# Causal mask of a fused self-attention: a TensorE product replaced by an add on VectorE, the subtraction of the maximum moved to GpSimd

### Which function is being tuned?

```python
h, hd = (16, 16)
qkv = (x @ W_qkv + b_qkv).reshape(b, s, h, 3 * hd)        # x normalised; b = 16, s = 64
logits = jnp.einsum('bshd,bkhd->bhsk', q, k) / np.sqrt(hd)
mask = k_pos > q_pos
logits = jnp.where(mask[None, None, :, :], -jnp.inf, logits)
attn = jax.nn.softmax(logits, axis=-1)
out = jnp.einsum('bhsk,bkhd->bshd', attn, v).reshape(b, s, d)
return out @ W_out + b_out
```

### What was edited?

The mask is no longer multiplied in: `rep_id` and its product go away, and each group's score products start and stop by themselves. The constant `causal` is made correct for both halves of 64 rows. VectorE adds the mask on the way out of PSUM into `aprob` and takes the maximum from there; GpSimd (`less_max`) subtracts the maximum in place and signals ScalarE. VectorE's `residual(n + 2)` moves ahead of the two groups, and ScalarE's `evac_sq(n + 1)` moves between the two exponentials.

```diff
 def attn_scores(n):                                   # TensorE
...
-    mm(S[g][:, :], rep_id[:, :], causal[:, :, :], start=True, stop=False)
     for b in range(2):
         last = mm(S[g][64 * b:64 * b + 64, :], sqT[:, g, 64 * b:64 * b + 64], bdk[:, g, b, :, :],
-                  start=False, stop=True)
+                  start=True, stop=True)
 def attn_max(n, g):                                   # VectorE
...
-    link(v.reduce_max(amx[:, hs, :], grid, AX.X), amax_step, 4 * n + 2 * g + 1)
-    v.tensor_tensor(aprob[:, hs, :], grid, amx[:, hs, :].to_broadcast([P, 8, SQ]),
-                    ALU.subtract).then_inc(amax_step, 1)
+    link(v.tensor_tensor(aprob[:, hs, :], grid, causal[:, :, :], ALU.add), amax_step, 4 * n + 2 * g + 1)
+    v.reduce_max(amx[:, hs, :], aprob[:, hs, :], AX.X).then_inc(amax_step, 1)
 def attn_step(n, u, load, proj, post, ahead, second): # VectorE
...
+    if ahead:
+        residual(n + 2)
     attn_max(n, 0)
     attn_max(n, 1)
-    if ahead:
-        residual(n + 2)
 def attn_exp(n, g):                                   # ScalarE
-    act.wait_ge(amax_step, 4 * n + 2 * g + 2)
+    act.wait_ge(asub_set, 2 * n + g + 1)
 def attn_step(...):                                   # ScalarE
...
     attn_exp(n, 0)
+    if proj:
+        evac_sq(n + 1)
     attn_exp(n, 1)
-    if proj:
-        evac_sq(n + 1)
 # GpSimd, constants
     fill(causal[:, :, :], 0.0)
-    pick(causal[:, :, :], ALU.is_ge, 0, [[0, 8], [-1, SQ]], 1, MASKED)
-    fill(rep_id[:, :], 0.0)
-    pick(rep_id[:, :].rearrange("p (b q) -> p b q", b=2), ALU.not_equal, 0, [[0, 2], [-1, SQ]], 1, 1.0)
+    for b in range(2):
+        pick(causal[64 * b:64 * b + 64, :, :], ALU.is_ge, 0, [[0, 8], [-1, SQ]], 1, MASKED)
 # GpSimd
+def less_max(n, half):
+    pool.wait_ge(amax_step, 4 * n + 2 * half + 2)
+    hs = slice(8 * half, 8 * half + 8)
+    g.tensor_tensor(aprob[:, hs, :], aprob[:, hs, :], amx[:, hs, :].to_broadcast([P, 8, SQ]),
+                    ALU.subtract).then_inc(asub_set, 1)
 def attn_step(n, u, load, proj, post, ahead, second): # GpSimd
+    less_max(n, 0)
+    less_max(n, 1)
     if proj:
         block_keys_low(n + 1)
```

More of the change, by code:

```diff
@@ L38 @@
 W_ALL, WK_ALL, SW_ALL = 16 * 3, 16 * 4, 16 * 6
-ACONST, FCONST = 22, 1
+ACONST, FCONST = 21, 1
 def build(nc, t, h_dram, out):
@@ L140, in build @@
         causal = sb("causal", [P, 8, SQ], BF16)
-        rep_id = sb("rep_id", [P, P], BF16)
         x2, x2b = (arena[:, k, :].rearrange("p (n d) -> p n d", n=NT) for k in (3, 4))
@@ L233, in build @@
             "z1T_mm", "z1T_set", "qk_mm", "sqT_set", "bdk_set", "bdk_low_set", "av_mm", "av_set"))
+        asub_set = sem("asub_set")
         as_mm, amax_step, aexp_set, apT_mm, apT_set, apv_mm, ao_step = (sem(n) for n in (
@@ L1313, in attn_step @@
                 attn_exp(n, 0)
-                attn_exp(n, 1)
                 if proj:
                     evac_sq(n + 1)
+                attn_exp(n, 1)
                 evac_aprobT(n, 0)
```

### What does the profiler show before the change?

One profiled execution on the slowest core, in us unless ns is written; L12 is line 12 of the kernel. 1 busy time (PEld: TensorE's weight loads), 2 busy tenths in 40 slices (PEclk: granted clock), 3 DMA queues, 4 the chain that ended last, 5 costly groups with the idle time before them and its releaser, 6 DMA issues.

```text
span 375.7 us, 8421 instructions
## 1 busy us (share of the span) xinstructions
PE 317.5 (85%) x2858; PEld 266.8 (71%) x2867; DVE 270.5 (72%) x740; ACT 220.4 (59%) x435; POOL 174.7 (47%) x202
## 2 busy tenths in 40 slices
PE   5687999999999988899999984005799999999992
PEld 2676878888788865566667653003699999999992
DVE  3653778787787887889899755985577787686730
ACT  3054774775867857473544466300298889888760
POOL 1248664263372373444444300831528665866433
PEclk9688999999999999999999997555799999999998
DMA  7753065350410104910000010000638668766222
GB/s 246 235 164 113 3 141 163 125 139 3 140 28 0 30 2 133 333 42 22 23 28 28 29 39 33 0 0 1 180 130 232 169 203 282 215 171 211 33 30 28
DMA packets 27310, 38.74 MB, mean 103 GB/s; under 512 B 3728, under 2 KB 20624, under 8 KB 27280
## 3 DMA queue, kind: packets, MB, share of 16 engines
q1 hardware_dynamic: 24208, 34.15, 29.2%
q0 software_dynamic: 3072, 4.20, 5.9%
HBM read 34.12 MB, written 4.21 MB: 102 GB/s over the span
## 4 chain that ended last, share of the span: by engine, by line
PE 63%; DVE 14%; DMA 6%; ACT 5%; issue 4%; POOL 3%; SPq 2%; POOLq 1%; DVEq 0%; ACTq 0%
PE bank L750 4%; PE bank L735 4%; PE bank L751 4%; PE bank L752 4%; PE bank L578 4%; PE bank L737 4%; PE bank L736 4%; DMA shared<-in_ctxT 3%; PE bank L561 3%; PE bank L471 3%; DVE over L1052 3%; PE bank L483 3%; PE bank L460 3%; PE bank L437 2%; PE bank L397 2%
## 5 line engine op out<-in xcount | busy, mean ns | idle before, releaser
L1596 POOL DMA_INDIRECT out<-y,tok_out x16 | 29.6, 1850 | 39.6 <-ACT y L1373 37.5
L1121 DVE TENSOR_TENSOR hid_l<-bank,hid_h 128x512 fp32r<-128x512 f32 x32 | 22.1, 692 | 26.7 <-ACT bank L1395 26.7
L750 PE MATMUL bank<-w_h,hid_h 128*128 128x256 f32 x128 | 37.6, 294 | 0.3 <-DVE hid_l L1121 0.3
L735 PE MATMUL bank<-exT_h,w_h 128*128 128x256 f32 x128 | 37.4, 292 | 0.4 <-DVE exT_l L1114 0.4
L1394 ACT ACTIVATE hid_h<-bank,b 128x256 fp32r<-128x256 f32 x64 | 32.4, 506 | 8.4 <-PE bank L737 8.4
L736 PE MATMUL bank<-exT_l,w_h 128*128 128x256 f32 x128 | 36.7, 287 | 0.0
L737 PE MATMUL bank<-exT_h,w_l 128*128 128x256 f32 x128 | 36.7, 287 | 0.0
L751 PE MATMUL bank<-w_l,hid_h 128*128 128x256 f32 x128 | 36.2, 283 | 0.0
L752 PE MATMUL bank<-w_h,hid_l 128*128 128x256 f32 x128 | 36.1, 282 | 0.0
L1534 POOL TENSOR_TENSOR arena<-skT,head_rows 128x512 f32<-128x512 f32 x16 | 20.1, 1275 | 34.5 <-ACT sqT L1286 34.5
L1192 ACT ACTIVATE arena<-arena,nmx 128x256 f32<-128x256 f32 x64 | 29.1, 504 | 8.7 <-DVE nmx L845 8.5
(11 more groups left out here) (236 smaller groups left out, 969.3 us busy)
## 6 DMA issues: line engine op xcount, KB each, us to landing
shared<-in_w SPq DMA_DIRECT2D x16, 1024.0 KB, 8.8
shared<-in_ctx SPq DMA_DIRECT2D x8, 512.0 KB, 5.2
shared<-in_ctxT SPq DMA_DIRECT2D x8, 512.0 KB, 5.9
shared<-rstd_dram SPq DMA_DIRECT2D x8, 256.0 KB, 4.5
b<-in_b SPq DMA_DIRECT2D x8, 128.0 KB, 3.5
out<-x SPq DMA_DIRECT2D x8, 128.0 KB, 1.7
h_dram<-hh SPq DMA_DIRECT2D x8, 128.0 KB, 1.7
arena<-in_x SPq DMA_DIRECT2D x1, 768.0 KB, 9.4
```

The costliest lines, as they stand in the source:

```text
L735: mm(to, w1_h[u][:, c, cols], exT_h[:, c, :], start=(c == 0), stop=False)
L750: mm(to, hid_h[:, f, cols], w2_h[u][:, f, :], start=(f == 0), stop=False)
L1121: v.tensor_tensor(hid_l[:, fs, :], bank[k][:, :].rearrange("p (f n) -> p f n", f=2), hid_h[:, fs, :].bitcast(FP32), ALU.subtract).then_inc ...
L1596: g.indirect_dma_start(out[:, :], bass.IndirectOffsetOnAxis(ap=tok_out[u][q][:, :], axis=0), y[u][q][:, :], None, compute_op=ALU.add).then ...
```

### How long did it take before?

| | us |
|---|---|
| time, median of 3 runs | 378.85 (376.16 to 379.56) |
| profiled execution: its own time, its span | 377.86, 375.7 |
| TensorE, VectorE, ScalarE, GpSimd busy in the span | 317.5, 270.5, 220.4, 174.7 |
| same, in 195 to 205 us (self-attention) | 9.37, 9.17, 4.13, 4.40 of 10.00 |
| granted TensorE clock in 195 to 205 us | 1.00 |
| one steady step of self-attention | 9.92 |

### What happened to the run time?

New time over old: 1.0187, so slower.

The changed kernel takes 1.0187 times the time before (95% interval 1.0144 to 1.0231), 7.1 us more than 378.9. Two of its four executions ran at a lower granted clock, 0.900 against 0.925, took 392.35 and 393.08 us and are left out of the ratio, which rests on the other two, 384.63 and 385.82 us (their mean, 385.2, is 6.3 us above the median before). The profiled execution is the one of 385.82 us; its span is 383.9.

The account below looks back on a forecast made before the run. A closed loop of waits through VectorE, GpSimd and ScalarE was to set the step, 11.06 us for 9.92; six steps' 6.8 us and the last two's 0.8 on 378.85 gave about 386.5 us, 8 times in 10 between 381.5 and 391.

Parts of the forecast that it names:

- That the order on VectorE sets the step and grows it from 9.92 to 11.06: Self-attention loop: residual, first group, GpSimd, exponential, evacuation and block_keys close a loop of about 11.06 us, against 9.92 before.
- done with the second group 1.6 us before block_keys: VectorE in a self-attention step: finishes the second group's passes about 1.6 us earlier than block_keys, then stands idle.
- The subtraction at 1.27 us: GpSimd's new pass in the loop: 1.27 us, the time of its own 128x512 product.
- One exponential and the evacuation at 1.57: ScalarE's part of the loop, one exponential and the query evacuation up to block_keys: 1.57 us (190.24 to 191.81).
- Residual and the first group at 3.45: VectorE's z_ffn, z_attn, residual and first group's two passes: about 3.45 us, from 4.79 with the second group.
- Six steps at 1.14, 6.8 us: The six self-attention steps with the residual ahead each grow by 1.14 us, 6.8 us together.
- TensorE's saving turns into idle time: TensorE in self-attention: the two dropped mask products, about 0.64 us a step, bring only idle time.
- the prediction's other way out: Loop through GpSimd and ScalarE slack, TensorE sets the step: 5.1 us saved, 373.8 us; faster by over 1%: 0.08.
- The last two steps at 0.8 us in all: Last two self-attention steps, without the residual: the longer way through GpSimd costs about 0.8 us in all.
- The sum: Whole kernel: 378.85 + 7.6, about 386.5 us.

### Why was the prediction right, and where its terms missed?

**The main cause.** The changed kernel is slower because two things that it does now stand in one closed loop of waits: VectorE computes the residual of pair n+2 before it serves the scores, and the scores then go through a pass on GpSimd. The loop is: residual, mask and maximum of the first group, subtraction on GpSimd, exponential, evacuation of queries and keys, block_keys, the rest of VectorE's list with the statistics of pair n-1, and the next step's z_ffn. In the changed kernel's trace this relay has no gap over 0.2 us (up to block_keys) and takes 3.55 + 0.07 + 1.04 + 0.04 + 1.43 + 4.67 = 10.80 us, while VectorE's own list takes 9.65 (the step of the kernel before without the mask product), and VectorE idles 1.07 us a step before block_keys.

**Either of the two undone is enough in the steady steps.** With the residual alone put back behind the two groups the step takes 9.65 us, and self-attention 83.8 us in place of 89.0 (81.1 before the change). With GpSimd's subtraction left out and the residual still ahead, the step takes 9.69 us, and self-attention 81.0. The residual's 1.48 us and the pass with its hand-off of 1.1 us each fit into the room that is there, with the evacuation between the exponentials, as long as the other is not in it; the costs do not add up. The times agree in direction, not closely: 382.8 us (ratio 1.0136) and 380.5 us (1.0049), against 385.2 (1.0187). With the residual put back 4 us over the kernel before are left, of which 2.7 are seen in self-attention's trace, lost in the first step and the last. With that one call moved ahead in the kernel before, and nothing else changed, the step takes 11.01 us and the kernel 385.7 us (1.021): as much as the whole change, by a loop that there goes through the second group's subtraction on VectorE and the second exponential. The third part, the evacuation between the exponentials, works for the kernel: put back behind them, the step is 12.1 us and the time 396.5.

**Step by step.** *That the order on VectorE sets the step and grows it from 9.92 to 11.06:* right in kind; it is 10.80, and 11.20 in the step in which the hardware loop turns round (9.65 and 10.00 in the kernel before, so that extra is older than the change). VectorE, said to be done with the second group 1.6 us before block_keys, ended it 1.27 us before, of which 1.07 were idle. *The subtraction at 1.27 us,* taken from GpSimd's other 128x512 product: too long, it takes 1.04. The Trainium skill, GPSIMD Engine Reference, section 3.1, puts a two-input elementwise pass at about 2.6 cycles an element of GpSimd's 1.2 GHz; as an estimate by that page 512 elements are 1.11 us, between the measured 1.27 and 1.04 and nearer to the latter. *One exponential and the evacuation at 1.57:* 1.43. *Residual and the first group at 3.45:* 3.55. *Six steps at 1.14, 6.8 us:* measured 6.05, because the second step grew by only 0.28 us.

**TensorE's saving turns into idle time:** true in the four steps in the middle, which are the same to 0.02 us with the mask product put back into the changed kernel, but not in two others. With the product put back the chain of waits runs through TensorE's list there, and they are 0.68 and 0.55 us longer. The prediction gave the saving nothing anywhere. The whole kernel took 388.4 us with the product (1.0265), 3.2 us more than without it, of which these two steps explain 1.2; the rest is open. It was also worth little before: with the product left out of the kernel before, the time is 378.1 us, ratio 0.9969 (0.9945 to 0.9993). So the prediction's other way out, that TensorE sets the step and 5.1 us are saved, had no room even with a slack loop: VectorE's 9.65 us stand right behind.

**The last two steps at 0.8 us in all:** the worst sized term; it measured 1.84 us. The 7th step became 0.56 us shorter and the last 2.40 us longer. In the last step nothing hides the way through GpSimd: 1.13 us. The other 1.27 us are the clock: the waits left TensorE busy for 0.51 of 2.00 us, after which the granted clock went from 1.00 to 0.76 and 0.50, its lower level of 1.2 GHz, and the output projection took 1.92 us in place of 1.03. In the kernels with the mask product put back and with the residual put back the clock stayed at 1.00 there, and the step took 13.26 and 13.25 us in place of 14.53. This was not foreseen, and since the second of them pauses exactly as the changed kernel does, what makes the clock fall there in one execution and later in another stays open. The Trainium skill, TensorE: Matmul & The Clock Gate, Part 1, says that the array's clock is halved when TensorE has been idle and restored by activity. The changed kernel's trace agrees in kind: the clock was back at 1.00 in 232 to 234 us.

**The sum** came out near (7.6 foreseen, 7.9 in the trace's self-attention, 7.1 by the ratio) because two errors cancel: 0.75 us too much for the six steps, 1.0 too little for the last two. That part is luck, as the clock's 1.27 us alone are more than the second error.

### What carries over to other kernels?

In a software-pipelined loop where two engines are nearly full, cost a reordering by the loop of dependences that it lengthens, not by busy time: add up the relay from one use of a result to its next use and compare it with each engine's own list. Work moved from the fullest engine is worth only the distance to the next limit, here 0.0 to 0.2 us of 0.64 in the steady steps. A pass moved to a slower engine can be free in the steady steps, if the call in front of it is not moved into its way; so undo one call at a time before judging the idea. Look at the first and last steps by themselves, since a wait that hides in the middle is open there: with the residual put back behind the groups the steady steps were as short as before the change, and the first step still cost 1.1 us more and the end of self-attention 2.1.

### What did the runs show of the hardware?

GpSimd's 128x512 fp32 subtraction with a broadcast operand, in place, took 1.04 us, its product of the same size 1.28 (there the broadcast runs over the heads, in the subtraction over the keys); VectorE took 0.68 to 0.69 us for each pass of this size, whether it read PSUM or SBUF. So GpSimd costs 1.5 to 1.9 times VectorE here, and the source made no difference to VectorE.

TensorE's granted clock fell from 1.00 to 0.50 in the changed kernel's last self-attention step although no pause of TensorE there was longer than 1.49 us. The same step with the same pauses (1.50 and 0.66 us) ran at 1.00 in the kernel with the residual put back, one profiled execution of each. So the pauses in a step do not by themselves tell whether the clock falls in it.
